# One DRAM tensor for all inputs of a core, and a broadcast load issued last

**Profiler page.** The page is one execution under the profiler, slowest core; times in us unless marked ns, Lnnn a source line. Parts: engine busy times, 40 slices in busy tenths (PEclk is TensorE's granted clock), DMA queues, the critical chain, the costliest instruction groups (busy, mean ns, idle before and its releaser), DMA issues.

```text
span 78.8 us, 1935 instructions; the slowest of 8 cores (77.1 to 78.8 us)
## 1 busy us (share of the span) xinstructions
PE 71.7 (91%) x768; PEld 48.2 (61%) x768; DVE 48.1 (61%) x124; ACT 41.9 (53%) x69; POOL 10.0 (13%) x22
## 2 busy tenths in 40 slices
PE   2988897669999999999999999999999999999960
PEld 1354776558877586776473576384447877778620
DVE  3256783954959935537999798710979608103660
ACT  2401591663999943807735656564747855736000
POOL 4912000700036002000002000000021300000000
DMA  0898989999960000000000000000000000000003
GB/s 0 242 174 207 349 200 280 303 246 278 310 213 27 0 8 0 0 0 0 0 0 0 12 0 0 0 0 0 0 0 8 0 8 0 0 0 8 0 20 96
DMA packets 3260, 5.89 MB, mean 75 GB/s; under 512 B 394, under 2 KB 730, under 8 KB 3252
## 3 DMA queue, kind: packets, MB, share of 16 engines
q1 hardware_dynamic: 3252, 5.78, 27.1%
HBM read 5.55 MB, written 0.23 MB: 73 GB/s over the span
## 4 chain that ended last, share of the span: by engine, by line
PE 64%; DMA 13%; DVE 11%; SPq 6%; issue 2%; POOL 1%
PE misc L652 23%; DMA wv_sb<-wv 13%; PE xb L771 9%; PE pvb L822 6%; PE xb L791 6%; PE misc L843 5%; PE misc L854 5%; SPq L373 5%; DVE negm L580 3%; DVE xs L512 3%; PE xb L784 2%; PE misc L822 2%; PE misc L835 1%; DVE stats L497 1%; PE xb L750 1%
## 5 line engine op out<-in xcount | busy, mean ns | idle before, releaser
L485 ACT ACTIVATE prob<-xb 125x896 f32<-125x896 f32 (+1 forms) x16 | 13.8, 917 | 5.9 <-PE xb L791 5.5
L588 DVE TENSOR_REDUCE negm<-xb 112x2 f32<-112x750 f32 x8 | 7.5, 936 | 6.4 <-PE xb L771 6.4
L476 ACT ACTIVATE mcopy<-xb 112x750 f32<-112x750 f32 x8 | 6.4, 796 | 7.6 <-PE xb L771 7.6
L652 PE MATMUL misc<-xT,wf_sb 128*128 128x224 f32 x32 | 7.5, 361 | 0.0
L771 PE MATMUL xb<-k2t,q2z 32*112 32x375 f32 x64 | 7.2, 517 | 0.2
L611 DVE STREAM_TRANSPOSE ot<-pvb 128x512 f32<-128x512 f32 (+1 forms) x4 | 2.6, 647 | 7.7 <-PE misc L822 4.9
L592 DVE TENSOR_REDUCE negm<-mcopy 112x2 f32<-112x750 f32 x8 | 7.2, 923 | 0.0
L400 POOL TENSOR_TENSOR rstd<-veps,mhalf 125x3 f32<-125x3 f32 (+2 forms) x5 | 3.5, 709 | 25.3 <-DVE veps L505 25.3
L652 PE MATMUL misc<-wv_sb,xsT 128*125 128x256 f32 x24 | 6.4, 391 | 0.0
L822 PE MATMUL pvb<-prob,v 125*17 125x112 f32 (+1 forms) x208 | 6.1, 260 | 0.0
L652 PE MATMUL misc<-xsT,wk_sb 128*128 128x375 f32 x16 | 6.0, 500 | 0.0
(11 more groups left out here) (99 smaller groups left out, 115.6 us busy)
## 6 DMA issues: line engine op xcount, KB each, us to landing
wf_sb<-wf SPq DMA_DIRECT2D x8, 256.0 KB, 11.1
xs<-src SPq DMA_DIRECT2D x2, 336.0 KB
wk_sb<-wk SPq DMA_DIRECT2D x2, 256.0 KB, 9.2
wv_sb<-wv SPq DMA_DIRECT2D x2, 256.0 KB, 11.0
wq1v_sb<-wq1v SPq DMA_DIRECT2D x1, 266.5 KB, 3.4
wps_sb<-wps SPq DMA_DIRECT2D x1, 256.0 KB, 8.0
wq_sb<-wq SPq DMA_DIRECT2D x1, 256.0 KB, 9.9
wpe_sb<-wpe SPq DMA_DIRECT2D x1, 256.0 KB, 11.1
```

The costliest lines, as they stand in the source:

```text
L476: act.held(A(mcopy[:, slot, :, :], xb[0:T, 2:4, 0:S], ACT.Copy), s_xf, upto(s_xf, (("max2", *s[1:]), 1))).then_inc(s_mc, 1)
L485: i = A(prob[0:n, slot_of(s, jp), :, :], xb[0:n, 2 * jp:2 * jp + 2, 0:MP * T], ACT.Exp, scale=SCALE)
L588: i = V.tensor_reduce(most, xb[0:T, 0:2, 0:S], axis=AX_X, op=ALU.max, negate=True)
L652: i = M(dst, lhs(k), rhs(k), start=(k == 0), stop=(k == n - 1))
```

**Starting point.**

| what | value |
|---|---|
| time, median of 3 (lowest to highest) | 80.48 us (80.29 to 82.85) |
| the profiled execution: time, span of its slowest core | 80.37 us, 78.8 us |
| busy share: PE, DVE, ACT, POOL | 91%, 61%, 53%, 13% |
| chain that ended last: PE, DMA, DVE, SPq | 64%, 13%, 11%, 6% |
| loads and stores of the core | 5.89 MB in 3260 packets |
| POOL idle until `rowb` landed | 7.5 us |
| `rowb`: issued, landed after | 4.77 us, 9.0 us |
| longest wait of TensorE for a load (`wv_sb`) | 1.3 us |

**Reference program.**

```python
x = layernorm(tgt, g1, b1)                       # tgt 16 x 112 x 256, float32
q, k, v = split_heads(x @ sa_wqkv)               # 16 heads of 16
wei = softmax(masked(q @ k.T * scale))           # causal and padding mask
result = tgt + merge(wei @ v) @ sa_wproj + sa_bproj
xq = layernorm(result, g2, b2)
xs = layernorm(src, g2, b2)                      # src 16 x 375 x 256
k2, v2 = split_heads(xs @ ed_wkv)
wei2 = softmax(split_heads(xq @ ed_wq) @ k2.T * scale)
result = result + merge(wei2 @ v2) @ ed_wproj + ed_bproj
h = relu(layernorm(tgt, g3, b3) @ ff_w1 + ff_b1)
result = result + h @ ff_w2 + ff_b2
```

**Patch.** The host concatenates the inputs of a core, in the order of the arguments, into one flat DRAM tensor, and each argument of `layer_kernel` becomes a slice of it. In the list of loads, `rowb` moves from eighth place to the last. The lists of the other engines stay as they are.

```diff
     sp = [
-        ('load', 'x'), ('load', 'wq1'), ('load', 'src0'), ('load', 'wk1'), ('load', 'wf2_0'), ('load', 'wf1_1'), ('load', 'wps'), ('load', 'rowb'),
-        ('load', 'wq2'), ('load', 'wv1'), ...
-        ('load', 'wv2'), ('load', 'wf2_1'), ('load', 'wk2'), ('load', 'rowa'), ('load', 'wpe'), ('load', 'wf2_3'), ('o3', 2), ('o3', 3),
+        ('load', 'x'), ('load', 'wq1'), ('load', 'src0'), ('load', 'wk1'), ('load', 'wf2_0'), ('load', 'wf1_1'), ('load', 'wps'), ('load', 'wq2'),
+        ...
+        ('load', 'wf2_1'), ('load', 'wk2'), ('load', 'rowa'), ('load', 'wpe'), ('load', 'wf2_3'), ('load', 'rowb'), ('o3', 2), ('o3', 3),
     ]
...
-        in_maps.append({n: np.ascontiguousarray(v) for n, v in given.items()})
+        shapes = {n: v.shape for n, v in given.items()}
+        in_maps.append({"given": np.concatenate([np.ravel(v) for v in given.values()])})
 
     nc = bass.Bass("TRN2", target_bir_lowering=False)
-    args = [nc.dram_tensor(n, v.shape, mybir.dt.from_np(v.dtype), kind="ExternalInput").ap() for n, v in in_maps[0].items()]
+    flat = nc.dram_tensor("given", in_maps[0]["given"].shape, F32, kind="ExternalInput").ap()
+    args, at = [], 0
+    for shape in shapes.values():
+        size = math.prod(shape)
+        axes = "abcd"[:len(shape)]
+        args.append(flat[at:at + size].rearrange(f"({' '.join(axes)}) -> {' '.join(axes)}", **dict(zip(axes[1:], shape[1:]))))
+        at += size
```

More of the change, by code:

```diff
@@ L1 @@
 from contextlib import ExitStack
+import math
 import numpy as np
@@ L73, in program_steps @@
     sp = [
-        ('load', 'x'), ('load', 'wq1'), ('load', 'src0'), ('load', 'wk1'), ('load', 'wf2_0'), ('load', 'wf1_1'), ('load', 'wps'), ('load', 'rowb'),
-        ('load', 'wq2'), ('load', 'wv1'), ('load', 'wf1_0'), ('load', 'wf2_2'), ('load', 'wf1_3'), ('load', 'src1'), ('load', 'wf1_2'),
-        ('load', 'wv2'), ('load', 'wf2_1'), ('load', 'wk2'), ('load', 'rowa'), ('load', 'wpe'), ('load', 'wf2_3'), ('o3', 2), ('o3', 3),
+        ('load', 'x'), ('load', 'wq1'), ('load', 'src0'), ('load', 'wk1'), ('load', 'wf2_0'), ('load', 'wf1_1'), ('load', 'wps'), ('load', 'wq2'),
+        ('load', 'wv1'), ('load', 'wf1_0'), ('load', 'wf2_2'), ('load', 'wf1_3'), ('load', 'src1'), ('load', 'wf1_2'), ('load', 'wv2'),
+        ('load', 'wf2_1'), ('load', 'wk2'), ('load', 'rowa'), ('load', 'wpe'), ('load', 'wf2_3'), ('load', 'rowb'), ('o3', 2), ('o3', 3),
     ]
```

**Outcome.** The kernel now needs 15.1% more time.

The changed kernel takes 92.81 us (median of 4, 91.93 to 92.99) against 80.55 us for the kernel before on the same chip: a ratio of 1.151, 95% interval 1.142 to 1.161, or 12.3 us more. The profiled execution took 92.78 us, its slowest core 91.2 us from first to last instruction (78.8 before), and its mean granted TensorE clock was 0.925 (1.0 before). The ratios leave out executions in which cores of one die took over 1% longer at a lower granted clock, or whose time was over 1.5% above the fastest of the same kernel.

What follows compares the result with a forecast made beforehand. The prediction took a chain through VectorE, not TensorE, to bound the kernel between 15 and 28 us. It added 9.1 us of delay from the late rowb to 80.5 us, giving 89.6 us, range 86.2 to 91.8 us.

Steps and rivals of the forecast that it cites:

- the sum: Whole kernel: 80.5 us before plus 9.1 us for VectorE's delayed maxima gives 89.6 us; a lower TensorE clock is left out.
- the single tensor is worth nothing: Loads: the one DRAM tensor removes no transfer and no byte, so it was given nothing.
- The way to a time that is not slower: Loads: one tensor read faster, all landed by some 16 us, time about 80 us; chances faster 0.02, within 2% 0.04.
- the chain between 15 and 28 us goes through VectorE and not TensorE: VectorE: waits run from the row maxima at 18.73 us to normalising the second source half at 23.83 us.
- The step of VectorE on the chain: Row maxima of self-attention batch 1, in order behind the late normalising: from 18.73 to about 27.8 us, by 9.1 us.
- I took 25.2 us: GpSimd gets rowb, issued at 14.43 us, at 25.2 us; with addition and rstd 26.8 us, with normalising 27.8 us.
- The clock: TensorE after the idle stretch: a clock lowered for a while would cost up to 2 us more, outside the 89.6 us.
- little of the stall is won back behind 28 us: After 28 us the chain is nearly all TensorE, and the cheap float32 work behind it was already due.

**Why the prediction was right about the stall and too low in its time.**

I predicted 89.6 us, 86.2 to 91.8 us; measured were 92.8 us. The direction was right, the time lay above the range. Two terms make up the 3.2 us between the two, to within 0.1 us: 2.4 us for a lower clock of TensorE, which the sum put at nothing, and 0.9 us by which the late load was sized too early.

**The main cause.** The broadcast load of the last two row biases, issued last, lands at about 26 us. GpSimd adds its two parts in the second step of its list, and the third step makes the reciprocal standard deviation (rstd) with which VectorE normalises the first source half. The values for that were ready at 12.15 us, but the step started at 26.86 us, because GpSimd had stood for 20.0 us at the addition. VectorE stood behind that rstd (11.9 us) and TensorE behind VectorE (9.6 us). With the addition moved three places down GpSimd's list, and the load as late as in the changed kernel, the kernel took 80.53 us, 0.996 (0.990 to 1.003) of the kernel before. So the whole loss goes back to that one wait: 10.0 us directly, and 2.4 us by the clock that fell in it (below).

**That the single tensor is worth nothing:** right. With it alone, and the load in its old place, the kernel took 80.6 us, 0.998 (0.995 to 1.001) of before; with the late load alone it took 92.0 us. The way to a time that is not slower, a tensor read so fast that all loads land by some 16 us, did not open either: with the single tensor alone that broadcast load landed 8.7 us after its issue, 9.0 us before.

**That the chain between 15 and 28 us goes through VectorE and not TensorE:** right. In the run with 140 extra matmuls (below), where the same steps run from 28 us on, a core that kept its clock had TensorE busy for only 8.13 of 10 us there and still needed the 60.0 us of the kernel before from VectorE's maxima to the end.

**The step of VectorE on the chain (the maxima of the second batch) moves from 18.73 to 27.8 us, by 9.1 us:** too small by 0.9 us. It moved to 28.74 us, by 10.0 us. The durations added up as foreseen (0.72 for the addition, 0.87 for the rstd, 1.06 us for the normalising). What was mis-sized was the landing of the load. I had one row for the end of the list: the load issued at 13.07 us let GpSimd go 11.4 us later. I took 25.2 us because the data rate falls off before that; the same delay from the last issue, 14.43 us, gives 25.8 us, and measured was a landing at 26.05 us, with little data left to move, as windows of the changed kernel show (last column GB/s):

```profile
23.00:24.00 1.00, 0.00 (x0) 0.00 (x0) 0.00 (x0) 0.00 (x0) 0.00 (x0) 1.00 0.46 119
24.00:25.00 1.00, 0.00 (x0) 0.00 (x0) 0.00 (x0) 0.00 (x0) 0.00 (x0) 0.58 0.17 49
25.00:26.00 1.00, 0.00 (x0) 0.00 (x0) 0.00 (x0) 0.00 (x0) 0.00 (x0) 0.50 0.03 10
```

**The clock: "if the idle stretch lowered TensorE's clock for a while, it would be up to 2 us more", and nothing in the sum.** This is the step that failed. It belonged into the sum, and it is 2.4 us on the slowest core (2.1 us in the mean of the eight). The lines above show the granted clock leave 1.0 after 24 us, with TensorE standing since about 19 us; it stayed at the lower of its two levels (1.2 of 2.4 GHz) until about 37.8 us, through nearly all of TensorE's work from the transposes of the first source half to the weighted values of the first batch. There the sixteen score matmuls took 2.11 us instead of 1.15, and VectorE waited 2.46 us for the weighted values. The Trainium skill, in TensorE: Matmul & The Clock Gate, section Part 1: The HAM clock gate, says that this gate has just these two levels and that a stretch of idleness brings back the lower one. The trace agrees: the granted clock goes from 1.00 to 0.50 while TensorE stands.

That the clock, and not the late loads, made this part was shown by filling the stretch with extra matmuls whose result nobody reads. With 140 of them the clock held on four cores of an execution and fell on four: those that held it needed 60.0 to 60.1 us from VectorE's step to the end, as in the kernel before; the others 61.4 to 62.9 us. With 155, and 24 in a second gap, all eight cores of the execution that can be compared held it from 16 to 38 us; the five that the extra matmuls did not hold up needed 60.0 to 60.1 us again. That execution took 91.09 us against 80.34 us for the kernel before, 10.8 us more instead of 12.3, and the 28 cores that can be compared took 88.0 us in the mean, where those of the changed kernel took 89.8 us. So the 2.4 us are shown core by core. In the time of the whole kernel only 1.5 us of them were seen to come back, in a single execution, in which two cores were late to the extra matmuls and set the end.

**That little of the stall is won back behind 28 us:** right. From VectorE's maxima on, a core at full clock needs the same 60.0 us as before, only some 10 us later.

**What to carry to other kernels.**

Before a load is moved back, find its first reader and read what stands behind that reader in the same engine's list: a result that is not needed until 33 us (here the summed bias) is still urgent if its step sits in front of one that is needed at 15 us. Moving the reader as well made the late load free (80.5 against 92.8 us). And a stall that leaves TensorE standing can cost more than its length, as it did here after 9.6 us: look up what the work right behind the stall (here some 9 us of it) takes at half the clock, and put the part that another engine waits for into the sum, not into the margin.

**What the runs showed of the hardware that I had not expected.**

- The granted clock also fell where TensorE was almost never idle for long. On one core (5) of the run with 140 extra matmuls TensorE was busy 8.66 of 9.5 us up to 28 us, then stood for 0.98, 0.65 and 0.60 us between short groups, and from about 31 us the same matmuls took 2.11 instead of 1.15 us. Core 6 stood as often and as long (1.09, 0.62, 0.65 and 0.60 us) and kept the full clock, so the length of single gaps does not tell the two apart. What did differ in that execution was the gap right before the transposes: 0.98 to 2.16 us on the four cores that fell, none to 0.62 us on the four that held. Which cores fall changed from one execution to the next.
- The clock took long to come back. On the slowest core of the changed kernel TensorE took up work again at 28.88 us and was busy for 9.11 of the 9.20 us up to 38 us, and the full clock returned only at about 37.8 us. On the eight cores the return came 6.5 to 8.9 us after the work resumed.
- The last load of the list landed 12.7 us after its issue, in a stretch where the core moved 49 and then 10 GB/s: it landed not when the data rate fell off, at about 24 us, but 2 us later. On the eight cores of the changed kernel GpSimd got it between 23.84 and 26.18 us, and the core that got it last was the slowest one. The Trainium skill, in DMA: Bandwidth & Descriptors, section Queues, rings and completion order, says that each DMA engine takes the descriptors of a ring in order, though a later write may finish before an earlier one; that the load issued last also came last is in line with it, though no run here shows the engines one by one.
